# Dense experts on one core: the down projection as three f16 products instead of one f32 product

## Chip, cores and metric

The kernel runs on one core of a Trainium2 chip. The metric is the device time of one execution in microseconds. The four compute engines, TensorE (PE), VectorE (DVE), ScalarE (ACT) and GpSimd (POOL), and the sync engine (SP) that issues most transfers, run their own instruction queues in order, and wait for each other by semaphores.

## What is computed

The reference is a two-layer model on 16 sequences of 371 rows and 128 channels: a convolution over time, full attention, routed experts, windowed attention, causal attention with normalised queries, and last a layer of eight dense experts with a softmax gate. Only that last layer matters here:

```python
gate = jax.nn.softmax(y @ gate_W + gate_b, axis=-1)
hid = jax.nn.gelu(jnp.einsum('bnd,edf->bnef', y, W1) + b1)
eo = jnp.einsum('bnef,efd->bned', hid, W2) + b2
out = jnp.einsum('bned,bne->bnd', eo, gate)
```

Here d is 128, f is 512 and e is 8; all is f32.

## The kernel before

The program has phases with a barrier of all engines between them. The first does the convolution, attention and routing of all sequences, the second runs the routed experts over tiles of sorted rows (1185 to 1376 us of the profile), the third is layer 1 up to the gate (1380 to 2590 us), the fourth is the dense experts.

In the third phase two sequences are in flight, one for each slot. A planner with a table of costs (`WORK`) sets the order in which the slots' pieces follow each other in each engine's queue (`plan`, `in_order`). POOL's pieces there are `combine` (it gathers the routed experts' rows of a sequence from DRAM into `rows_in` by three indirect transfers), `bproj` (memsets of the margins) and `bheads` (some subtractions of the attention). In `combine` of sequence 0, POOL also calls `expert_weights(pool, 1)` (L568 to L577): the weights `W1` land in the tile `down` (128 partitions x 4096 f32), are cast to `up_hi` (f16), the rest is subtracted into `up_lo` (f16), and then `W2` lands in `down` and stays as f32. Behind it in POOL's queue stands the gather of sequence 1. DVE adds those rows in L1656.

The fourth phase, from L1718, takes sequence and expert together as step n = 0 to 127. Each engine has its loop:

- PE: `up(n)` makes the hidden values of step n in four chunks of 128 features x 371 rows, each in one PSUM bank, by three f16 products (`up_hi` with `yT_hi`, `up_hi` with `yT_lo`, `up_lo` with `yT_hi`; L1767 to L1769). Then `down_to(n - 1)` (L1771) makes the down projection of the step before from the four chunks of `d.hid`, in f32, one product for each chunk. `rows_out` (L1781), once a sequence, adds the bias by the gate and turns the sum back into rows.
- ACT: for each chunk the gelu out of PSUM into `d.hid` (f32, L1813). There are two sets of buffers, used by n % 2.
- DVE: multiplies the down projection (in PSUM) with the gate of that expert (L1837, called gating below), and once a sequence adds the result to `h_all` (`add_rows`).
- POOL: adds the gated values of the experts up (L1852 for the first of a sequence, L1855 for the others).
- SP: fetches `yT` and the gate of a sequence and stores the output.

A weight or a value `x` is split as `x_hi` = f16(x) and `x_lo` = f16(x - x_hi); a product of two such numbers is made of three f16 products, without the one of the two low parts.

Of the kernel before, what the change touches and what calls it, by code (L numbers as in the profile page):

```python
# [9 lines left out]
F16 = mybir.dt.float16  # L10
# [10 lines left out]
TP = NT * P  # L21
# [226 lines left out]
def tower(nc, w, out):  # L248
    with ExitStack() as ctx:
# [176 lines left out]
        def table(parts, shape, dt=F32):  # L426
# [12 lines left out]
        Table.expert, Table.row, Table.tail = table(1, [ROUTED], I32), table(1, [ROUTED], I32), table(1, [E], I32)  # L439

        experts = {n: signal("experts_" + n) for n in """tables_ready tails_zeroed rowsT_psum rowsT_hi rowsT_lo
            hid_psum gelu_done hidT_psum hidT_ready down_psum down_ready zeros_set gated summed out_psum h_ready
            h_stored""".split()}
        numbers = [x.num for x in experts.values()]
        experts_range = range(numbers[0], numbers[-1] + 1)
# [9 lines left out]
        for q in SLOTS:  # L455
            d = Dense()
            halves.append(d)
            at = 0
            arena = slots[q].arena
            d.gateB = arena[:, at:at + E * T].rearrange("p (e n) -> p e n", e=E)  # L460
            at += E * T
            d.hid = arena[:, at:at + FC * T].rearrange("p (c n) -> p c n", c=FC)
            at += FC * T
            d.yT_hi, d.yT_lo = (arena[:, a:a + TP // 2].bitcast(F16)[:, 0:T] for a in (at, at + TP // 2))
            at += TP
            d.gated, d.acc = arena[:, at:at + T], arena[:, at + T:at + 2 * T]
            at += 2 * T
            d.gateT = arena[0:E, at:at + T]
            at += T
            assert at <= ARENA  # L470
# [90 lines left out]
        def next_phase():  # L561
# [3 lines left out]
            nc.gpsimd.sem_clear(experts_range)  # L565
            nc.all_engine_barrier()

        def expert_weights(pool, f):  # L568

            g = nc.gpsimd  # L570
            g.dma_start(flat(down[:]), flat(w[f"m{f}_W1"])).then_inc(expert_loaded, 16)
            pool.wait_ge(expert_loaded, 32 * f + 16)
            g.tensor_copy(flat(up_hi[:]), flat(down[:])).then_inc(up_made, 1)
            pool.wait_ge(up_made, 2 * f + 1)
            g.tensor_tensor(flat(up_lo[:]), flat(down[:]), flat(up_hi[:]), ALU.subtract).then_inc(up_made, 1)
            pool.wait_ge(up_made, 2 * f + 2)
            g.dma_start(flat(down[:]), flat(w[f"m{f}_W2"])).then_inc(expert_loaded, 16)  # L577


        runs = runs_of(COUNT_A)  # L580
# [522 lines left out]
        with nc.Block() as block:  # L1103
# [574 lines left out]
            @block.gpsimd  # L1678
            def _(pool):
                g = nc.gpsimd  # L1680

                def combine(z):
                    if z.k:
                        pool.wait_ge(z.s["combined"], z.at("combined", 0))
                    for t in range(NT):
                        g.indirect_dma_start(
                            out=z.rows_in[0:ROWS[t], t, :], out_offset=None, in_=sorted_y,
                            in_offset=bass.IndirectOffsetOnAxis(ap=place_i[0:ROWS[t], z.seq, t:t + 1], axis=0))\
                            .then_inc(z.gathered, 16)
                    if z.seq == 0:  # L1690
                        expert_weights(pool, 1)
                    yield

                def bproj(z):
                    pool.wait_ge(z.s["hn_ready"], z.at("hn_ready", 1))
                    for x in (z.k1_hi, z.k1_lo):
                        g.memset(x[:, :, 0:HALF], 0.0)
                        g.memset(x[:, :, HALF + TP:], 0.0)
                    g.memset(z.V1_lo[:, :, :, D1:], 0.0)
                    g.memset(z.V1_hi[:, :, :, D1:], 1.0)  # L1700
                    g.memset(z.Mexp[:], 0.0).then_inc(z.s["margins_set"], 1)
                    yield

                def bheads(z):
                    for t in range(NT):
                        u = 4 * t + 3
                        pool.wait_ge(z.s["p_hi"], z.at("p_hi", u + 1))
                        g.tensor_tensor(z.P1_lo[:, u % RING, :], z.P1f[:, u % 2, :], z.P1_hi[:, u % RING, :], ALU.subtract)\  # L1708
                            .then_inc(z.s["p_lo_pool"], 1)
                        yield  # L1710

                stages = {"combine": combine, "bproj": bproj, "bheads": bheads}
                in_order("POOL", stages, runs, LAYER1, order)
                pool.wait_ge(expert_loaded, 64)
        next_phase()


        with nc.Block() as block:  # L1718
# [35 lines left out]
            @block.tensor  # L1754
            def _(pe):
                mm = nc.tensor.matmul

                def up(n):
                    seq, e = divmod(n, E)
                    d = halves[seq % 2]  # L1760
                    if e == 0:
                        pe.wait_ge(d.y_loaded, 32 * (seq // 2 + 1))
                    for c in range(FC):
                        if n:
                            pe.wait_ge(s["gelu_done"], FC * (n - 1) + c + 1)
                        to = hid_bank(n, c)
                        mm(to, up_hi[:, e, tile(c)], d.yT_hi, start=True, stop=False)  # L1767
                        mm(to, up_hi[:, e, tile(c)], d.yT_lo, start=False, stop=False)  # L1768
                        mm(to, up_lo[:, e, tile(c)], d.yT_hi, start=False, stop=True).then_inc(s["hid_psum"], 1)  # L1769

                def down_to(n):  # L1771
                    e = n % E
                    d = halves[n % 2]
                    if n >= 2:
                        pe.wait_ge(s["gated"], n - 1)
                    for c in range(FC):
                        pe.wait_ge(s["gelu_done"], FC * n + c + 1)
                        i = mm(bank[:, 4 + n % 2, 0:T], down[:, e, c, :], d.hid[:, c, :], start=c == 0, stop=c == FC - 1)  # L1778
                    i.then_inc(s["down_psum"], 1)

                def rows_out(seq):  # L1781

                    d = halves[seq % 2]
                    pe.wait_ge(d.gateT_loaded, 16 * (seq // 2 + 1))
                    pe.wait_ge(s["summed"], E * (seq + 1))
                    if seq >= 2:
                        pe.wait_ge(s["h_ready"], seq - 1)
                    for t in range(NT):
                        to = bank[0:ROWS[t], 6 + seq % 2, tile(t)]
                        at = slice(P * t, P * t + ROWS[t])  # L1790
                        mm(to, d.gateT[:, at], res["m1_b2"][:], start=True, stop=False)  # L1791
                        i = mm(to, d.acc[:, at], ident[:], start=False, stop=True)  # L1792
                    i.then_inc(s["out_psum"], 1)

                LAG = 3
                for n in range(N + LAG):
                    if n < N:
                        up(n)
                    if 1 <= n <= N:
                        down_to(n - 1)  # L1800
                    if n >= E + LAG - 1 and (n - LAG + 1) % E == 0:
                        rows_out((n - LAG + 1) // E - 1)

            @block.scalar
            def _(act):
                for n in range(N):
                    seq, e = divmod(n, E)
                    d = halves[n % 2]
                    for c in range(FC):
                        act.wait_ge(s["hid_psum"], FC * n + c + 1)  # L1810
                        if n >= 2 and c == 0:
                            act.wait_ge(s["down_psum"], n - 1)
                        nc.scalar.activation(d.hid[:, c, :], hid_bank(n, c), ACT.Gelu_apprx_tanh,  # L1813
                                             bias=res["m1_b1"][:, e, c:c + 1]).then_inc(s["gelu_done"], 1)

            @block.vector
            def _(dve):
# [8 lines left out]
                    i.then_inc(s["h_ready"], 1)  # L1826

                LAG = 3
                for n in range(N + LAG):
                    if n < N:  # L1830
                        seq, e = divmod(n, E)
                        if e == 0:
                            dve.wait_ge(halves[seq % 2].gateB_loaded, 16 * (seq // 2 + 1))
                        dve.wait_ge(s["down_psum"], n + 1)
                        if n >= 2:
                            dve.wait_ge(s["summed"], n - 1)
                        v.tensor_tensor(halves[n % 2].gated, bank[:, 4 + n % 2, 0:T], halves[seq % 2].gateB[:, e, :], ALU.mult)\  # L1837
                            .then_inc(s["gated"], 1)
                    if n >= E + LAG - 1 and (n - LAG + 1) % E == 0:
                        add_rows((n - LAG + 1) // E - 1)  # L1840

            @block.gpsimd
            def _(pool):
                g = nc.gpsimd
                for n in range(N):
                    seq, e = divmod(n, E)
                    d = halves[seq % 2]
                    pool.wait_ge(s["gated"], n + 1)
# [69 lines left out]
```

## Time and profile before

| | us |
|---|---|
| median of 3 runs (3212.08 to 3222.25) | 3220.26 |
| the profiled execution | 3208.84 |
| its span, first to last instruction | 3206.7 |
| PE busy in the span | 2423.5 (76%) |
| DVE busy | 1620.1 (51%) |
| ACT busy | 1073.2 (33%) |
| POOL busy | 309.0 (10%) |
| chain that ended last: the f32 down projection, L1778 | 10% of the span |

The profile is of one execution. Busy shares over the span are means over phases with different limits, so the table tells only where to look. In the last phase PE is busy throughout; in layer 1 DVE is busy three quarters of the time and PE somewhat less; at the start of layer 1 all wait for POOL. The matmuls' ends are modelled, so that consecutive starts, rather than durations, give PE's pace. The trace shows an f32 product as two records.

### The profile page before, as it was taken

What the parts mean: (1) busy time and instruction counts of PE and PEld (TensorE: products, weight loads), DVE (VectorE), ACT (ScalarE), POOL (GpSimd) and SP (SyncE); (2) the same over time, 40 slices, a digit from 0 to 9 for tenths busy, and PEclk for the clock granted to TensorE, in tenths of its full rate; (3) what the DMA queues carried; (4) which work ended last, traced back from release to release, by engine and by line L of the source; (5) the groups of instructions that cost most, each with busy time, mean ns of one, the idle gap of its engine ahead of it and who ended that gap; (6) DMA issues with size and microseconds to landing.
All of it is one profiled execution on the core that took longest, in us unless ns stands there. A gap on an engine that the chain in (4) does not pass through costs nothing. (4 is left out here: it accounts for less than half of the span.)

```text
span 3206.7 us, 37616 instructions
## 1 busy us (share of the span) xinstructions
PE 2423.5 (76%) x13420; PEld 1364.9 (43%) x13420; DVE 1620.1 (51%) x4593; ACT 1073.2 (33%) x2295; POOL 309.0 (10%) x396
## 2 busy tenths in 40 slices
PE   3876777777777748946757667767677679999999
PEld 1433333333333325624334344444343346666665
DVE  6354554434454523437777777777777721111111
ACT  3443334343443322312222223222222234444443
POOL 1000000000000000021011101010101001111111
PEclk8878777788887768967667676666666679999999
DMA  4011111111110001110000000000000011111110
GB/s 121 18 34 34 26 27 26 27 25 25 35 34 22 23 20 45 46 63 6 11 8 8 13 3 13 6 13 4 13 8 8 6 49 48 51 64 54 48 48 29
DMA packets 65317, 93.48 MB, mean 29 GB/s; under 512 B 15056, under 2 KB 59148, under 8 KB 61550
## 3 DMA queue, kind: packets, MB, share of 16 engines
q1 hardware_dynamic: 60462, 76.58, 8.7%
q0 software_dynamic: 4672, 14.51, 1.4%
q8 instruction: 110, 1.80, 0.2%
q14 instruction: 73, 0.60, 0.1%
HBM read 61.07 MB, written 14.02 MB: 23 GB/s over the span
## 5 line engine op out<-in xcount | busy, mean ns | idle before, releaser
L1813 ACT ACTIVATE s_arena<-bank,s_m_b 128x371 f32<-128x371 f32 x512 | 254.8, 571 | 344.1 <-PE bank L1769 344.1
L1778 PE MATMUL bank<-s_arena,s_down 128*128 128x371 f32 x1024 | 340.7, 474 | 0.0
L1837 DVE TENSOR_TENSOR s_arena<-bank,s_arena 128x371 f32<-128x371 f32 x128 | 69.7, 545 | 531.2 <-PE bank L1778 531.2
L717 PE MATMUL bank<-s_arena,s_V 128*65 128x371 f32 (+1 forms) x768 | 269.0, 486 | 2.6 <-ACT s_arena L807 2.6
L1778 PEld LDWEIGHTS bank<-s_arena,s_down 128*128 128x128 f32 x1024 | 190.1, 190 | 102.4
L887 DVE TENSOR_REDUCE s_Mx<-bank 128x2 f32<-128x742 f32 x192 | 170.5, 924 | 73.9 <-PE bank L686 71.8
L1395 ACT ACTIVATE s_arena<-bank 96x512 f32<-96x512 f32 x192 | 113.8, 593 | 176.9 <-PE bank L1225 134.6
L1767 PE MATMUL bank<-s_arena,s_up_hi 128*128 128x371 f16 x512 | 165.0, 322 | 7.3 <-DMA s_arena<-yT_lo_all 7.3
L707 PE MATMUL bank<-s_arena 128*128 128x371 f16 x384 | 138.0, 360 | 42.2 <-ACT s_arena L790 42.2
L803 ACT ACTIVATE s_arena<-bank 128x371 f32<-128x371 f32 x384 | 160.4, 475 | 25.8 <-PE bank L708 17.2
L1769 PE MATMUL bank<-s_arena,s_up_lo 128*128 128x371 f16 x512 | 165.1, 323 | 0.0
L1768 PE MATMUL bank<-s_arena,s_up_hi 128*128 128x371 f16 x512 | 165.0, 322 | 0.0
L1148 PE MATMUL bank<-s_c_ident,s_hn 128*128 128x128 f32 x96 | 27.9, 426 | 180.7 <-DVE s_hn L1499 109.2
L686 PE MATMUL bank<-s_arena 64*128 64x371 f16 x384 | 117.4, 414 | 50.9 <-DVE s_Mx L887 41.0
L717 PEld LDWEIGHTS bank<-s_arena,s_V 128*65 128x65 f32 (+1 forms) x768 | 108.3, 142 | 111.4 <-issue 99.8
L940 POOL DMA_INDIRECT sorted_x<-s_hn,s_place_i x48 | 50.2, 1046 | 1087.0 <-DVE s_place_i L925 1077.3
L828 DVE TENSOR_TENSOR s_arena<-bank,s_arena 64x384 f16<-64x384 f32 x128 | 71.2, 556 | 164.3 <-ACT s_arena L779 160.9
L779 ACT ACTIVATE s_arena<-bank 64x384 f16<-64x384 f32 x256 | 124.3, 486 | 71.8 <-PE bank L626 66.1
L1467 DVE TENSOR_TENSOR s_arena<-s_arena 96x512 f16<-96x512 f32 (+3 forms) x240 | 141.6, 590 | 8.3
L1575 DVE CAST s_arena<-s_arena 96x512 f16<-96x512 f32 x192 | 89.8, 468 | 96.7 <-PE bank L1139 62.9
L708 PE MATMUL bank<-s_arena,s_KB 73*128 73x371 f16 x384 | 138.2, 361 | 0.0
L1708 POOL TENSOR_TENSOR s_arena<-s_arena 96x512 f16<-96x512 f32 x48 | 55.4, 1155 | 844.3 <-DVE s_arena L1575 844.3
(334 smaller groups left out, 5178.0 us busy)
## 6 DMA issues: line engine op xcount, KB each, us to landing
s_arena<-gateT_all SPq DMA_DIRECT2D x16, 1484.0 KB, 6.4
s_arena<-s_arena SPq DMA_DIRECT2D x160, 96.0 KB, 2.0
s_arena<-parts_all SPq DMA_DIRECT2D x16, 742.0 KB, 5.8
s_down<-in_m_W POOLq DMA_DIRECT2D x4, 2048.0 KB, 8.6
s_arena<-sorted_x SPq DMA_DIRECT2D x54, 64.0 KB, 1.8
sorted_y<-s_arena SPq DMA_DIRECT2D x54, 64.0 KB, 1.5
s_rows_in<-in_x SPq DMA_DIRECT2D x16, 187.5 KB, 2.4
out<-s_h_all SPq DMA_DIRECT2D x32, 64.0 KB
```

The costliest lines, as they stand in the source:

```text
L707: mm(bank[:, z.b + t, 0:T], z.KS[:, i, tile(t)], z.QS[:, i, 0:T], start=True, stop=False)
L708: mm(bank[:, z.b + t, 0:T], z.KB[:, i, tile(t)], z.QB[0:D0 + H0 + 1, i, 0:T], start=False, stop=True)\
L717: n = mm(bank[0:D0 + 1, z.b + 3, 0:T], z.V[0:ROWS[k], k, hd, :], z.P[0:ROWS[k], hd % 2, k, :], start=k == 0, stop=k == NT - 1)
L779: fn((z.KS if i % 2 else z.QS)[0:D0, 2 * (i // 2) + a, :], bank[D0 * a:D0 * a + D0, z.b + i % 4, 0:TP], ACT.Copy).then_inc(z.s["qk_hi"], 1)
L803: fn(z.P[:, i % 2, t, :], bank[:, z.b + t, 0:T], ACT.Exp, scale=ROOT).then_inc(s["exp_done"], 1)
L887: v.tensor_reduce(z.Mx[:, 2 * i:2 * i + 2], bank[:, b:b + 2, 0:T], AX, ALU.max)\
L1467: return v.tensor_tensor(to, x, high, ALU.subtract)
L1767: mm(to, up_hi[:, e, tile(c)], d.yT_hi, start=True, stop=False)
L1768: mm(to, up_hi[:, e, tile(c)], d.yT_lo, start=False, stop=False)
L1769: mm(to, up_lo[:, e, tile(c)], d.yT_hi, start=False, stop=True).then_inc(s["hid_psum"], 1)
L1778: i = mm(bank[:, 4 + n % 2, 0:T], down[:, e, c, :], d.hid[:, c, :], start=c == 0, stop=c == FC - 1)
L1813: nc.scalar.activation(d.hid[:, c, :], hid_bank(n, c), ACT.Gelu_apprx_tanh, bias=res["m1_b1"][:, e, c:c + 1]).then_inc(s["gelu_done"], 1)
```

## The change

The down projection becomes three f16 products. For this the gelu results and the weights `W2` are split:

- POOL casts each chunk of `d.hid` to `d.hid_hi`; DVE subtracts into `d.hid_lo` (both are new f16 tiles in the arena). Both do this for step n + 1 ahead of their own work on step n.
- PE waits for `hid_hi` ahead of the first and for `hid_lo` ahead of the third product of each chunk.
- ACT, ahead of a gelu into a buffer, waits until `hid_lo` of two steps before is made (before: until the down projection of two steps before is made).
- `W2` is loaded expert by expert, 256 KB each, into the tile `Wo`, which the first phase has done with, and split into two f16 halves of `down`. This is in `expert_weights(pool, 1)`, at its old place.

```diff
+        down_hi, down_lo = (down[:, E // 2 * i:E // 2 * i + E // 2, :, :].rearrange("p e c n -> p (e c n)").bitcast(F16)
+                            .rearrange("p (e c n) -> p e c n", e=E, c=FC) for i in range(2))
...
-            g.dma_start(flat(down[:]), flat(w[f"m{f}_W2"])).then_inc(expert_loaded, 16)
+            if f == 0:
+                g.dma_start(flat(down[:]), flat(w["m0_W2"])).then_inc(expert_loaded, 16)
+                return
+            land = res["Wo"][:]
+            for e in range(E):
+                g.dma_start(flat(land), flat(w["m1_W2"][:, e])).then_inc(expert_loaded, 16)
+                pool.wait_ge(expert_loaded, 64 + 16 * e)
+                g.tensor_copy(flat(down_hi[:, e]), flat(land)).then_inc(up_made, 1)
+                pool.wait_ge(up_made, 5 + 2 * e)
+                g.tensor_tensor(flat(down_lo[:, e]), flat(land), flat(down_hi[:, e]), ALU.subtract).then_inc(up_made, 1)
+                pool.wait_ge(up_made, 6 + 2 * e)
...
-                pool.wait_ge(expert_loaded, 64)
+                pool.wait_ge(up_made, 4 + 2 * E)
...
+                    to = bank[:, 4 + n % 2, 0:T]
                     for c in range(FC):
-                        pe.wait_ge(s["gelu_done"], FC * n + c + 1)
-                        i = mm(bank[:, 4 + n % 2, 0:T], down[:, e, c, :], d.hid[:, c, :], start=c == 0, stop=c == FC - 1)
+                        pe.wait_ge(s["hid_hi"], FC * n + c + 1)
+                        mm(to, down_hi[:, e, c, :], d.hid_hi[:, c, :], start=c == 0, stop=False)
+                        mm(to, down_lo[:, e, c, :], d.hid_hi[:, c, :], start=False, stop=False)
+                        pe.wait_ge(s["hid_lo"], FC * n + c + 1)
+                        i = mm(to, down_hi[:, e, c, :], d.hid_lo[:, c, :], start=False, stop=c == FC - 1)
...
-                        if n >= 2 and c == 0:
-                            act.wait_ge(s["down_psum"], n - 1)
+                        if n >= 2:
+                            act.wait_ge(s["hid_lo"], FC * (n - 2) + c + 1)
...
-                for n in range(N + LAG):
-                    if n < N:
+                for n in range(-1, N + LAG):
+                    if n + 1 < N:
+                        d = halves[(n + 1) % 2]
+                        for c in range(FC):
+                            dve.wait_ge(s["hid_hi"], FC * (n + 1) + c + 1)
+                            v.tensor_tensor(d.hid_lo[:, c, :], d.hid[:, c, :], d.hid_hi[:, c, :], ALU.subtract)\
+                                .then_inc(s["hid_lo"], 1)
+                    if 0 <= n < N:
...
-                for n in range(N):
+                for n in range(-1, N):
+                    if n + 1 < N:
+                        d = halves[(n + 1) % 2]
+                        for c in range(FC):
+                            pool.wait_ge(s["gelu_done"], FC * (n + 1) + c + 1)
+                            if n >= 1 and c == 0:
+                                pool.wait_ge(s["down_psum"], n)
+                            g.tensor_copy(d.hid_hi[:, c, :], d.hid[:, c, :]).then_inc(s["hid_hi"], 1)
+                    if n < 0:
+                        continue
```

Below are two places where instructions move, each as it stands before and after. First POOL's queue at the start of layer 1, before (`s_down` is the weights' tile, `s_rows_in` the gathered rows; the first two rows are the gather of sequence 0, the last two that of sequence 1):

```order
L1686 DMA s_rows_in<-sorted_y,s_place_i 128x128 x2
L1686 DMA s_rows_in<-sorted_y,s_place_i 115x128
L571 DMA s_down<-in_m_W 128x4096
L573 CAST s_up_hi<-s_down 128x4096 [waits expert_loaded]
L575 TENSOR_TENSOR s_up_lo<-s_down,s_up_hi 128x4096 [waits up_made]
L577 DMA s_down<-in_m_W 128x4096 [waits up_made]
L1686 DMA s_rows_in<-sorted_y,s_place_i 128x128 x2
L1686 DMA s_rows_in<-sorted_y,s_place_i 115x128
```

The same place after:

```order
L577 DMA s_down<-in_m_W 128x4096
L579 CAST s_up_hi<-s_down 128x4096 [waits expert_loaded]
L581 TENSOR_TENSOR s_up_lo<-s_down,s_up_hi 128x4096 [waits up_made]
L588 DMA s_Wo<-in_m_W 128x512 [waits up_made]
L590 CAST s_down<-s_Wo 128x512 [waits expert_loaded]
L592 TENSOR_TENSOR s_down<-s_Wo,s_down 128x512 [waits up_made]
```

The last three rows stand there eight times, one after the other, and then the gather of sequence 1 (now L1702) follows. In the place of one transfer there are eight of them, eight casts and eight subtractions, all of them ahead of that gather.

Second, DVE's queue in the dense-expert phase, from its first instruction, before (`s_arena` holds the phase's tiles, `bank` is PSUM):

```order
L1837 TENSOR_TENSOR s_arena<-bank,s_arena 128x371 [waits experts_down_psum,gateB_loaded0]
L1837 TENSOR_TENSOR s_arena<-bank,s_arena 128x371 [waits experts_down_psum]
L1837 TENSOR_TENSOR s_arena<-bank,s_arena 128x371 [waits experts_summed,experts_down_psum] x6
L1837 TENSOR_TENSOR s_arena<-bank,s_arena 128x371 [waits experts_summed,experts_down_psum,gateB_loaded1]
L1837 TENSOR_TENSOR s_arena<-bank,s_arena 128x371 [waits experts_summed,experts_down_psum] x2
L1824 TENSOR_TENSOR s_h_all<-bank,s_h_all 128x128 [waits experts_out_psum]
```

The same place after:

```order
L1854 TENSOR_TENSOR s_arena<-s_arena 128x371 [waits experts_hid_hi] x8
L1863 TENSOR_TENSOR s_arena<-bank,s_arena 128x371 [waits experts_down_psum,gateB_loaded0]
L1854 TENSOR_TENSOR s_arena<-s_arena 128x371 [waits experts_hid_hi] x4
L1863 TENSOR_TENSOR s_arena<-bank,s_arena 128x371 [waits experts_down_psum]
L1854 TENSOR_TENSOR s_arena<-s_arena 128x371 [waits experts_hid_hi] x4
```

Four subtractions of the next step (L1854, both inputs in `s_arena`) now stand ahead of every gating. On POOL it is alike: four casts of the next step (L1878) stand ahead of every add, the first of the four waiting for the down projection of the step before last too.

## Rows read from the trace of the kernel before

**Rows 1.** Busy time by stretch: us, then PE, PEld, DVE, ACT, POOL, granted clock, DMA share, GB/s

```profile
2700.00:2800.00 100.00, 100.00 (x459) 61.00 (x458) 12.62 (x27) 42.16 (x86) 16.67 (x21) 1.00 0.12 39
652.40:686.50 34.10, 23.87 (x109) 12.36 (x107) 19.32 (x33) 14.11 (x31) 0.00 (x0) 0.90 0.20 47
```

**Rows 2.** Timeline of PE, dense experts: start us, us, engine line op, tiles, count

```profile
2597.03 0.49 PE L1767 MATMUL bank<-s_arena,s_up_hi 128*128 128x371 f16 x1 [7.29 <-DMA s_arena<-yT_lo_all]
...
2901.00 2.66 PE L1778 MATMUL bank<-s_arena,s_down 128*128 128x371 f32 x8
2903.50 0.32 PE L1767 MATMUL bank<-s_arena,s_up_hi 128*128 128x371 f16 x1
...
2905.39 2.66 PE L1778 MATMUL bank<-s_arena,s_down 128*128 128x371 f32 x8
...
3201.72 0.75 PE L1792 MATMUL bank<-s_c_ident,s_arena 128*115 128x128 f32 x2
```

**Rows 3.** Timeline of DVE and POOL, dense experts

```profile
2903.76 0.54 DVE L1837 TENSOR_TENSOR s_arena<-bank,s_arena 128x371 f32<-128x371 f32 x1 [3.90 <-PE bank L1778]
...
2904.37 0.49 POOL L1852 COPY s_arena<-s_arena 128x371 f32<-128x371 f32 x1 [3.59 <-DVE s_arena L1837]
2908.72 0.84 POOL L1855 TENSOR_TENSOR s_arena<-s_arena 128x371 f32<-128x371 f32 x1 [3.86 <-DVE s_arena L1837]
```

**Rows 4.** Timeline, start of layer 1; in brackets idle time before and its releaser

```profile
1396.11 7.92 POOL L575 TENSOR_TENSOR s_up_lo<-s_down,s_up_hi 128x4096 f16<-128x4096 f32 x1
1404.32 0.58 POOL L577 DMA_DIRECT2D s_down<-in_m_W  x1 [0.30 <-POOL s_up_lo L575]
1405.20 1.02 POOL L1686 DMA_INDIRECT s_rows_in<-sorted_y,s_place_i  x1 [0.30 <-issue]
...
1408.98 0.17 POOL L1697 MEMSET s_arena<- 128x64 f16 x1
1409.07 0.17 POOL L1698 MEMSET s_arena<- 128x64 f16 x1
...
1413.51 0.88 DVE L1656 SCALAR_TENSOR_TENSOR s_h_all<-s_rows_in,s_top_all,s_h_all 128x128 f32<-128x128 f32 x3 [22.56 <-DMA s_rows_in<-sorted_y,s_place_i]
...
1418.57 0.90 PE L1148 MATMUL bank<-s_c_ident,s_hn 128*128 128x128 f32 x3 [26.66 <-DVE s_hn L1499]
```

**Rows 5.** Line L535, a subtraction on DVE: count, ns min/median/max, first and last start, forms

```profile
L535 DVE TENSOR_TENSOR s_Wp_lo<-s_arena,s_Wp_hi x1: 272/272/272, 26.4 to 26.4; 128x128 f16<-128x128 f32 x1
L535 DVE TENSOR_TENSOR s_Wqkv_lo<-s_arena,s_Wqkv_hi x1: 540/540/540, 26.6 to 26.6; 128x384 f16<-128x384 f32 x1
```

**Rows 6.** Timeline of POOL and DVE in the first phase

```profile
37.17 3.59 POOL L573 CAST s_up_hi<-s_down 128x4096 f16<-128x4096 f32 x1 [7.96 <-DMA s_down<-in_m_W]
37.92 2.87 DVE L856 TENSOR_SCALAR s_ve<-s_mv 128x3 f32<-128x3 f32 x1
40.85 7.93 POOL L575 TENSOR_TENSOR s_up_lo<-s_down,s_up_hi 128x4096 f16<-128x4096 f32 x1
...
52.23 0.17 DVE L856 TENSOR_SCALAR s_ve<-s_mv 128x3 f32<-128x3 f32 x1
```

**Rows 7.** Timeline of POOL and DVE, layer 1

```profile
1596.77 1.01 DVE L1467 TENSOR_TENSOR s_arena<-bank,s_arena 128x384 f32<-128x384 f32 x2
1596.94 1.15 POOL L1708 TENSOR_TENSOR s_arena<-s_arena 96x512 f16<-96x512 f32 x1 [12.48 <-DVE s_arena L1575]
...
1643.16 1.27 POOL L1708 TENSOR_TENSOR s_arena<-s_arena 96x512 f16<-96x512 f32 x1 [30.79 <-DVE s_arena L1575]
1643.45 1.52 DVE L1467 TENSOR_TENSOR s_arena<-s_arena 96x512 f16<-96x512 f32 x1
```

**Rows 8.** DMA issues by line: count, KB each, median us from issue to landing

```profile
s_down<-in_m_W POOLq DMA_DIRECT2D x4, 2048.0 KB, 8.6
...
s_rows_in<-in_x SPq DMA_DIRECT2D x16, 187.5 KB, 2.4
...
s_arena<-in_Wk SPq DMA_DIRECT2D x1, 256.0 KB, 3.5
```

More of the change, by code:

```diff
@@ L441, in tower @@
         experts = {n: signal("experts_" + n) for n in """tables_ready tails_zeroed rowsT_psum rowsT_hi rowsT_lo
-            hid_psum gelu_done hidT_psum hidT_ready down_psum down_ready zeros_set gated summed out_psum h_ready
+            hid_psum gelu_done hid_hi hid_lo hidT_psum hidT_ready down_psum down_ready zeros_set gated summed out_psum h_ready
             h_stored""".split()}
@@ L463, in tower @@
             at += FC * T
+            d.hid_hi, d.hid_lo = (arena[:, a:a + FC * TP // 2].bitcast(F16).rearrange("p (c n) -> p c n", c=FC)[:, :, 0:T]
+                                  for a in (at, at + FC * TP // 2))
+            at += FC * TP
             d.yT_hi, d.yT_lo = (arena[:, a:a + TP // 2].bitcast(F16)[:, 0:T] for a in (at, at + TP // 2))
```

## The prediction

> **What bounds the kernel now.** I read the table by stretch first. In the dense-expert stage (2597 to 3203 us) PE is busy all of the time at the full granted clock, 1.00, that is its 2.4 GHz level, while DVE, ACT and POOL work 13, 42 and 17 us in 100 [rows 1]. So here the length of PE's work is the length of the stage. The engine timeline then gives one expert step: twelve f16 products of the up projection start from 2903.50 and the down projection starts at 2905.39, so 1.89 us; before it the down projection runs from 2901.00 to 2903.50, so 2.50 us, in eight records (each f32 product is two) [rows 2]. One step is 4.39 us, 128 of them 562 us; from 2597.03 to 3202.47 the stage takes 605 us [rows 2], so 43 are left for the sixteen row sums and the two ends, at most 2.7 for a row sum. The others finish early: DVE's gating takes 0.54 us, POOL's add 0.84 [rows 3].
>
> The second place is the start of layer 1, where POOL loads and splits the weights of these experts. PE idles 26.66 us there, because DVE waits 22.56 us for the second sequence's gathered rows, and POOL issues that gather only behind the weights [rows 4]. Nothing else has work there: whatever lengthens POOL's run lengthens the kernel.
>
> **The change, part by part.**
>
> *Down projection.* Eight f32 records go, twelve f16 products come, of the same shape as the up projection's: 1.89 instead of 2.50 us [rows 2]. If PE stays the bound that is 0.61 x 128 = 78 us less. It needs 3.78 us a step from PE, plus at most 2.7/8 = 0.34 for the row sums, 4.12 in the mean.
>
> *The split.* POOL gets four casts a step ahead of its add, DVE four subtractions ahead of its gating. No 371-wide cast on POOL stands in the trace; the f32 copy of that shape takes 0.49 [rows 3] and the 4096-wide cast 3.59 [rows 6], 0.83 ns an element, so a 371-wide cast is 0.31 (its elements alone) to 0.49; I take 0.49, the row of the same shape. DVE's subtraction of an f16 from an f32 tensor, both in SBUF, takes 0.54 for 384 elements and 0.27 for 128 [rows 5], so 0.53 for 371. The gelu sets keep their pace of one chunk in 0.47, which PE gives.
>
> *What this split waits for.* In both queues the order closes a ring: casts of step n+1, then DVE's four subtractions, then its gating of step n, then POOL's add of step n, then casts of n+2. PE runs a step ahead, so it does not enter. If the two engines ran freely side by side, the ring would be: 0.49 + 3 x 0.41 for the casts (POOL starts an instruction about 0.08 before the last ends, by the memsets at 1408.98 and 1409.07, 0.17 each [rows 4]), 0.07 to the signal (2904.30 to 2904.37 [rows 3]), 0.53 for the last subtraction, 0.46 for the gating, 0.07, and 0.84 - 0.08 for the add: 3.6 us, less than PE's 3.78. Then PE would remain the bound.
>
> But the trace shows that they do not run side by side. During POOL's 3.59 us cast, a DVE instruction on three columns takes 2.87 instead of 0.17 and ends at 40.79, with the cast (40.76) [rows 6]. The very subtraction that is to be used, L1467 with both inputs in SBUF, starts at 1643.45 behind a POOL instruction that ends at 1644.43, takes 1.52, and ends 0.54 after it, with 512 elements [rows 7]. With one input in PSUM nothing is seen: two at 1596.77 under a POOL instruction take 1.01 together [rows 7]. So gating is free, subtractions and POOL's work take turns. A subtraction that has waited costs 0.40 from POOL's end (371/512 of 0.54), a cast that has waited at least its elements, 0.31, at most 0.49; I take 0.35.
>
> The Trainium skill, page "SBUF — State Buffer", section "Who interferes with whom", says the same as a rule: a VectorE instruction with two SBUF inputs contends with a GpSimd instruction that reads SBUF, and whichever issues first holds the shared ports for the whole instruction. The rows above agree; by that rule the ring below holds, without it the 3.6 us ring does.
>
> Ring with turns: the second cast has begun before the first subtraction's signal, so it goes first, and from then on they alternate. Casts 0.49 and 0.41 (0.90); subtraction 0.40 (1.30), cast 0.35, subtraction 0.40, cast 0.35, subtraction 0.40 (2.80); the last subtraction 0.45 (3.25); gating 0.46 (3.71); signal 0.07, add 0.84, overlap -0.08: 4.54. Every eighth add is a copy of 0.49, so 4.50 in the mean. 128 x 4.50 = 576, and an estimated 9 to fill and drain (the first up projection, its gelu and casts, the last gating, add and row sum): 585 against 605 now. The sixteen row sums vanish beside POOL and DVE, since 4.12 is less than 4.50. If POOL starts nothing early, two places gain 0.08 each: 4.66, 605, no gain. I take the middle, **-10 us**. So most of PE's 78 us goes into a new bound.
>
> *The load.* One 2 MB transfer becomes eight of 256 KB, each landing in the space of Wo, cast, subtracted, and only then the next, all ahead of the second gather. A round: landing 2.65 (2.4 for 187.5 KB, 8.6 for 2 MB, in line [rows 8]); cast 0.49 + 141 x 0.83 ns = 0.61; 0.09 between (40.76 to 40.85 [rows 6]); subtraction 1.15, that of 512 elements [rows 7]; 0.30 to the next issue (1404.03 to 1404.32 [rows 4]): 4.80. Eight are 38.4, less the 0.88 from the old issue to the gather (1404.32 to 1405.20 [rows 4]): **+37.5 us**. The bounds of the landing are 2.4 (187.5 KB) and 3.5 (256 KB among others at the start) [rows 8]: +35 to +44. What would hide it is work of sequence 0, but DVE has the second sequence's rows next in its order, and it is idle for 22.56 us already [rows 4]. POOL's wait at the end of layer 1, now for the split weights, is met long before.
>
> *PE's clock.* PE will wait about 0.4 us a step. In a stretch with PE busy 23.87 of 34.10 us the granted clock was 0.90 [rows 1], so I cost it at nothing, with the other end below.
>
> Sum: -10 + 37.5 = +27. Against the profiled execution, 3208.84, that is 3236. Its time lies 11.4 below the median of the runs shown, 3220.26, so against the median 3247. I forecast the median, **3247**; its own range, by the bounds of load and ring, 3232 to 3265.
>
> **The rivals.**
>
> *DVE and POOL work side by side* (the change is then faster). PE stays the bound, -78 + 37.5 = -41, 3179. It decides wherever the ring falls under (605 - 37.5 - 9)/128 = 4.36 us. Against it: the cast at 37.17 and the L1467 row at 1643.45; for it: the change's subtractions are short, and both rows have a long POOL instruction ahead.
>
> *POOL keeps its turn* while its next cast is already queued, and DVE's subtractions follow after all four: 1.72 + 0.40 + 3 x 0.45 + 0.46 + 0.07 + 0.76 = 4.76, mean 4.72, stage 613, +8 + 37.5 = +45, 3266. No row shows two POOL instructions in a row with DVE waiting.
>
> *Each subtraction gets in before the next cast.* If POOL takes longer from one instruction to the next than DVE to the signal: rounds of 0.07 + 0.53 + 0.35 behind the first cast, last subtraction done at 3.94, ring 5.19, stage 673, +68 + 37.5 = +105, 3325. The 0.09 us on POOL between a cast and the subtraction that needs it, at 40.76 [rows 6], speak for it, the memsets against.
>
> *PE's clock falls.* With gaps in its work it spends part of the stage at the 1.2 GHz level, where a product takes twice as long and a step 7.6 us. Each tenth of the stage so spent would cost 0.1 x 128 x 3.1 = 40 us, 3287. The row with PE busy at 70% and clock 0.90 speaks against much of it.
>
> **How the numbers follow.** Forecast 0.53, POOL keeps its turn 0.17, subtraction first 0.10, clock 0.07, side by side 0.13. The range 3205 to 3310 leaves out side by side and most of subtraction first, 0.2. About 0.3%, 10 us, is what a measurement of this kernel can tell from no change. Faster by more: 0.14 (side by side, and a little of a ring with cheap turns). Within: 0.08, where load and ring both come out at their low ends. Slower: 0.78.
>
> **What would show it.** Down products of 0.16 us each, but PE waiting for the subtraction on DVE and busy under 95% in the dense stage; subtractions of 0.8 us in place of 0.53, casts of 0.49 twice and then longer; POOL and DVE taking turns with no overlap; a step of about 4.5 us with row sums that cost nothing. PE's idle time at the start of layer 1 of 64 us in place of 26.66. It is wrong if the subtractions take 0.53 under POOL's casts, if DVE's wait for the second rows does not grow, or if the clock is under 1.00 in the stage.

## The result

The changed kernel takes 3241.58 us (median of five runs, 3235.85 to 3243.55) against 3217.77 for the kernel before (3208.56 to 3222.25): a ratio of 1.0075, 95% interval 1.0054 to 1.0096. That is +23.8 us; the forecast was +27 and 3247. The profiled execution took 3241.84 us, its span is 3240.0.

The spans can be taken apart at two marks, the gather of the second sequence and PE's first product of the dense stage.

| stretch (us) | before | after | difference | forecast |
|---|---|---|---|---|
| weights made, to second gather | 1404.32 to 1405.20 | 1409.66 to 1451.26 | +40.7 | +37.5 |
| dense stage, first product to last | 2597.03 to 3202.47 | 2647.18 to 3235.78 | -16.8 | -10 |
| all else | | | +9.4 | 0 |

The last row is code that the change leaves alone (the first two phases, and layer 1 from the second gather on). The profiled execution of before lies 9 us under its median, so this row is mostly a matter of which execution was profiled; the two rows above it sum to +23.9, and the medians differ by 23.8.

**Start of layer 1.** The timeline of POOL there (start, length, both in us, engine, line, operation; in brackets the idle time before and what ended it), to be held against [rows 4]:

```profile
1401.45 7.92 POOL L581 TENSOR_TENSOR s_up_lo<-s_down,s_up_hi 128x4096 f16<-128x4096 f32 x1
1409.66 0.60 POOL L588 DMA_DIRECT2D s_Wo<-in_m_W  x1 [0.30 <-POOL s_up_lo L581]
...
1414.93 0.55 POOL L588 DMA_DIRECT2D s_Wo<-in_m_W  x1 [0.30 <-POOL s_down L592]
1417.98 0.60 POOL L590 CAST s_down<-s_Wo 128x512 f16<-128x512 f32 x1 [2.49 <-DMA s_Wo<-in_m_W]
1418.66 1.15 POOL L592 TENSOR_TENSOR s_down<-s_Wo,s_down 128x512 f16<-128x512 f32 x1
1420.11 0.55 POOL L588 DMA_DIRECT2D s_Wo<-in_m_W  x1 [0.30 <-POOL s_down L592]
...
1451.26 1.01 POOL L1702 DMA_INDIRECT s_rows_in<-sorted_y,s_place_i  x1 [0.27 <-POOL s_down L592]
```

The timeline of DVE in the same place:

```profile
1457.01 0.88 DVE L1672 SCALAR_TENSOR_TENSOR s_h_all<-s_rows_in,s_top_all,s_h_all 128x128 f32<-128x128 f32 x3 [59.98 <-DMA s_rows_in<-sorted_y,s_place_i]
```

And that of PE:

```profile
1462.06 0.90 PE L1164 MATMUL bank<-s_c_ident,s_hn 128*128 128x128 f32 x3 [64.08 <-DVE s_hn L1515]
```

One round goes from 1414.93 to 1420.11, 5.18 us, and POOL is idle for half of it, waiting for the landing. DVE waits 59.98 us for the second sequence's rows in place of 22.56, PE 64.08 in place of 26.66.

**Dense stage.** First by stretch (length, busy time of PE, weight loads, DVE, ACT, POOL, granted clock, DMA share, GB/s), as [rows 1]:

```profile
2800.00:2900.00 100.00, 96.70 (x566) 53.06 (x564) 72.16 (x120) 43.70 (x88) 69.64 (x110) 1.00 0.18 58
```

PE issues 566 products in 100 us. At the 3.78 us that 24 of them take when nothing is waited for (runs 2 and 4 below), that is 89 us of work, so the 96.70 overstates it (the ends are modelled). DVE went from 13 to 72, POOL from 17 to 70. The granted clock is 1.00, the 2.4 GHz level, as before.

Then one turn of the ring. The timeline of POOL in the changed kernel, taken in small pieces so that each instruction has its row:

```profile
2902.24 0.84 POOL L1890 TENSOR_TENSOR s_arena<-s_arena 128x371 f32<-128x371 f32 x1 [1.38 <-DVE s_arena L1863]
2903.03 0.50 POOL L1878 CAST s_arena<-s_arena 128x371 f16<-128x371 f32 x1
2903.46 0.50 POOL L1878 CAST s_arena<-s_arena 128x371 f16<-128x371 f32 x1
2903.90 0.81 POOL L1878 CAST s_arena<-s_arena 128x371 f16<-128x371 f32 x1
2904.66 0.80 POOL L1878 CAST s_arena<-s_arena 128x371 f16<-128x371 f32 x1
2906.84 0.84 POOL L1890 TENSOR_TENSOR s_arena<-s_arena 128x371 f32<-128x371 f32 x1 [1.39 <-DVE s_arena L1863]
```

DVE in the same turn:

```profile
2903.56 0.80 DVE L1854 TENSOR_TENSOR s_arena<-s_arena 128x371 f16<-128x371 f32 x1 [1.40 <-POOL s_arena L1878]
2904.27 0.83 DVE L1854 TENSOR_TENSOR s_arena<-s_arena 128x371 f16<-128x371 f32 x1
2905.02 0.83 DVE L1854 TENSOR_TENSOR s_arena<-s_arena 128x371 f16<-128x371 f32 x1
2905.78 0.54 DVE L1854 TENSOR_TENSOR s_arena<-s_arena 128x371 f16<-128x371 f32 x1
2906.23 0.53 DVE L1863 TENSOR_TENSOR s_arena<-bank,s_arena 128x371 f32<-128x371 f32 x1
```

Lay the ends on one line: cast 2903.96, subtraction 2904.36, cast 2904.71, subtraction 2905.10, cast 2905.46, subtraction 2905.85. Each follows the other engine's end by 0.35 to 0.40 us, whatever its own row says of its length: the rows begin when an instruction is issued, and the 0.80 to 0.83 hold the wait for the turn. The last subtraction has no cast beside it and takes 0.54. From add to add, 2902.24 to 2906.84, it is 4.60 us. Over the stage a turn is 4.60 seven times in eight and 4.26 where the add is the copy of a sequence's first expert, 4.55 in the mean.

The groups of instructions by line (busy us and mean ns of one; idle time before, with its releaser) say the same of the whole stage:

```profile
L1854 DVE TENSOR_TENSOR s_arena<-s_arena 128x371 f16<-128x371 f32 x512 | 352.1, 747 | 172.4 <-POOL s_arena L1878 172.4
L1878 POOL CAST s_arena<-s_arena 128x371 f16<-128x371 f32 x512 | 311.4, 651 | 59.2 <-ACT s_arena L1833 59.2
L1890 POOL TENSOR_TENSOR s_arena<-s_arena 128x371 f32<-128x371 f32 x112 | 94.2, 841 | 154.1 <-DVE s_arena L1863 154.1
L1798 PEld LDWEIGHTS bank<-s_arena,s_down 128*128 128x128 f16 x512 | 49.5, 97 | 129.7 <-DVE s_arena L1854 116.1 <-issue 0.2
```

DVE waits for POOL's casts, POOL's adds for DVE's gating, and PE for the subtractions. The chain that ended last, which ran through the f32 products before, now lies on POOL (the page's shares of the span by engine):

```profile
POOL 11%; issue 7%; PE 0%; DMA 0%; POOLq 0%; DVE 0%; ACT 0%; SPq 0%; DVEq 0%
```

DVE's share of the ring is not named there; the chain has it as "issue". Only the timeline shows that the 1.39 us ahead of each add, from the last cast's end at 2905.46, are DVE's third and fourth subtraction and its gating.

### The profile page after: what moved, and what is told of

It is laid out like the page before. It is cut to its first block and busy times, and to the rows that moved or that the text cites. A ratio compares the mean times of both kernels' runs of the same rounds, so it can differ in the third digit from the quotient of the medians.

```text
span 3240.0 us, 40191 instructions
## 1 busy us (share of the span) xinstructions
PE 2408.7 (74%) x13932; PEld 1316.4 (41%) x13932; DVE 1965.8 (61%) x5105; ACT 1072.0 (33%) x2295; POOL 629.2 (19%) x931
## 5 line engine op out<-in xcount | busy, mean ns | idle before, releaser
L1854 DVE TENSOR_TENSOR s_arena<-s_arena 128x371 f16<-128x371 f32 x512 | 352.1, 747 | 172.4 <-POOL s_arena L1878 172.4
L1878 POOL CAST s_arena<-s_arena 128x371 f16<-128x371 f32 x512 | 311.4, 651 | 59.2 <-ACT s_arena L1833 59.2
L1798 PE MATMUL bank<-s_arena,s_down 128*128 128x371 f16 x512 | 167.4, 327 | 20.3 <-DVE s_arena L1854 0.3
L1795 PE MATMUL bank<-s_arena,s_down 128*128 128x371 f16 x512 | 164.9, 322 | 1.6 <-POOL s_arena L1878 1.6
L1796 PE MATMUL bank<-s_arena,s_down 128*128 128x371 f16 x512 | 164.9, 322 | 0.0
L1591 DVE CAST s_arena<-s_arena 96x512 f16<-96x512 f32 x192 | 96.3, 502 | 93.2 <-PE bank L1155 58.9
## 6 DMA issues: line engine op xcount, KB each, us to landing
s_rows_in<-in_x SPq DMA_DIRECT2D x16, 187.5 KB, 2.4
```

Source lines behind the costliest of these rows:

```text
L1795: mm(to, down_hi[:, e, c, :], d.hid_hi[:, c, :], start=c == 0, stop=False)
L1796: mm(to, down_lo[:, e, c, :], d.hid_hi[:, c, :], start=False, stop=False)
L1798: i = mm(to, down_hi[:, e, c, :], d.hid_lo[:, c, :], start=False, stop=c == FC - 1)
L1854: v.tensor_tensor(d.hid_lo[:, c, :], d.hid[:, c, :], d.hid_hi[:, c, :], ALU.subtract)\
L1878: g.tensor_copy(d.hid_hi[:, c, :], d.hid[:, c, :]).then_inc(s["hid_hi"], 1)
```

## The experiments

The forecast has two steps to be tested: that the load lies on the path with all its length, and that the dense stage is set by a ring of POOL and DVE in which subtractions and POOL's work take turns at the SBUF. The rivals: the load stands only where something would wait anyway; the ring is long by its order and signals alone; PE's own waits are the bound.

**1. The load spread over later sequences.** `expert_weights` stops behind the first weights; the rest becomes a function for one expert, called behind the gathers of nine sequences, which splits what has landed and starts the next transfer:

```diff
                     if z.seq == 0:
                         expert_weights(pool, 1)
+                    if 2 <= z.seq <= 2 + E:
+                        expert_down(pool, z.seq - 2)
                     yield
```

> The changed kernel, but the second weights are no longer loaded and split in one run ahead of the second sequence's gather: POOL issues the transfer of expert e behind the gathers of sequence e+2 and splits it behind the gathers of sequence e+3. Theory (the load lies wholly on the path): DVE's idle time ahead of the second sequence's rows falls from 60 us to about 20, PE's from 64 to about 25, and the kernel takes about 40 us less than the changed one, 3201 us, that is 16 us less than the kernel before (the dense stage's gain alone). Rival 1 (the 41 us only stand where other work would have waited anyway, and the same time is lost later): no change, 3241. Rival 2 (eight splits of 1.75 us each take the SBUF from DVE in later sequences, where DVE is the busiest engine): 8 x 1.75 = 14 us come back, 3215. The dense stage stays at 588 us.

Measured: 3195.83 us (3195.09 to 3201.06) beside 3214.86 for the kernel before, ratio 0.995 [0.9936, 0.9963]. Before stands 2.9 lower in these runs than in those of the result, so against the changed kernel it is -42.8 us by the differences to before. DVE's timeline at the second sequence in this run:

```profile
1409.65 0.88 DVE L1679 SCALAR_TENSOR_TENSOR s_h_all<-s_rows_in,s_top_all,s_h_all 128x128 f32<-128x128 f32 x3 [19.01 <-DMA s_rows_in<-sorted_y,s_place_i]
```

The idle time is 19.01 us in place of 59.98, so 41 us are gone, and the dense stage is as it was (2601.43 to 3189.19, 587.8). The load's 41 us lay on the path with all their length. Eight splits beside later sequences cost too little to be seen: from the second gather to the dense stage it is 1197.5 us here and 1195.9 in the changed kernel, and the kernels with the same code there (before, after, runs 2 to 4) take from 1191.8 to 1197.6. What is left, -19 us against before, is mostly the dense stage's gain (605.4 to 587.8).

**2. One input of the subtraction in PSUM.** The instruction keeps its place, its width and its waits:

```diff
+                v.memset(bank[:, 7, 400:401], 0.0).then_inc(s["zeros_set"], 1)
+                dve.wait_ge(s["zeros_set"], 1)
...
-                            v.tensor_tensor(d.hid_lo[:, c, :], d.hid[:, c, :], d.hid_hi[:, c, :], ALU.subtract)\
+                            v.tensor_tensor(d.hid_lo[:, c, :], bank[:, 7, 400:401].to_broadcast([P, T]), d.hid_hi[:, c, :], ALU.subtract)\
```

The row sums of all sequences use PSUM bank 6, so that bank 7 is free for the column.

> The changed kernel, but each of DVE's subtractions takes its first operand from one PSUM column of zeros, read 371 times, in place of the gelu result in SBUF (so the low halves are minus the high ones, and the output is not the reference's; the row sums use one PSUM bank in turn in place of two). Order, counts and widths of all instructions stay. Theory (two SBUF inputs on DVE and POOL's work take turns): the subtractions take 0.53 us in place of 0.75, POOL's casts 0.49 each, the ring is 3.6 us, PE with 3.78 and row sums is the bound again, the dense stage takes about 128 x 4.12 + 9 = 536 us in place of 588.6, the kernel 3189 (52 less than the changed one). Rival (the ring is 4.6 us long by its order and signals alone): subtractions as long as before, dense stage 588, 3241. Rival (a PSUM operand is itself slower): subtractions over 0.6 us with casts at 0.49.

**3. The same column in SBUF.** One thing is changed back from run 2:

```diff
-                            v.tensor_tensor(d.hid_lo[:, c, :], bank[:, 7, 400:401].to_broadcast([P, T]), d.hid_hi[:, c, :], ALU.subtract)\
+                            v.tensor_tensor(d.hid_lo[:, c, :], d.hid[:, c, 0:1].to_broadcast([P, T]), d.hid_hi[:, c, :], ALU.subtract)\
```

> The counterpart of the run with the PSUM column, with one thing changed back: the subtraction's first operand, again one column read 371 times, lies in SBUF (the first column of the gelu chunk) in place of PSUM; the output is not the reference's here either. Theory (it is the second SBUF input that makes DVE and POOL take turns, not the gelu result being read or its 371 columns): subtractions 0.75 us and casts about 0.61 in the mean, ring 4.6, dense stage 588, the kernel as the changed one, 3241. Rival (one column costs nothing in SBUF, or the PSUM run was faster through its row sums or its zeros): as the PSUM run, dense 528, 3175.

Measured: with the column in PSUM 3175.05 us (3167.38 to 3176.6), ratio 0.9871 [0.9854, 0.9887]; with it in SBUF 3239.14 (3235.69 to 3242.33), ratio 1.0074 [1.0058, 1.0089], which is the changed kernel's 1.0075. The dense stage takes 527.7 us with PSUM, where 536 was expected, and 588.7 with SBUF. The two groups of instructions by line (busy us, mean ns, idle time before and its releaser) of the run with PSUM:

```profile
L1856 DVE TENSOR_TENSOR s_arena<-bank,s_arena 128x371 f16<-128x371 f32 x512 | 245.3, 541 | 199.7 <-POOL s_arena L1880 199.6
L1880 POOL CAST s_arena<-s_arena 128x371 f16<-128x371 f32 x512 | 236.3, 500 | 90.6 <-ACT s_arena L1833 90.6
```

The same two of the run with SBUF:

```profile
L1856 DVE TENSOR_TENSOR s_arena<-s_arena 128x371 f16<-128x371 f32 x512 | 352.2, 747 | 167.0 <-POOL s_arena L1880 167.0
L1880 POOL CAST s_arena<-s_arena 128x371 f16<-128x371 f32 x512 | 311.9, 652 | 58.1 <-ACT s_arena L1833 58.1
```

So nothing but the place of one operand decides: subtractions of 541 or 747 ns, casts of 500 or 652. The order, the signals and the queues are the same in both, and the rival that they alone make the ring long falls; so does the one that a PSUM operand is itself slower (541 ns, where it wanted over 600). Both runs leave out the true low halves, so they show what the place of an operand does, and not a kernel that has it there with the right result. In the run with PSUM the instructions overlap freely; two rows of POOL's timeline:

```profile
2904.14 0.50 POOL L1880 CAST s_arena<-s_arena 128x371 f16<-128x371 f32 x1
2904.58 0.50 POOL L1880 CAST s_arena<-s_arena 128x371 f16<-128x371 f32 x1
```

Two of DVE's in the same stretch:

```profile
2904.23 0.55 DVE L1856 TENSOR_TENSOR s_arena<-bank,s_arena 128x371 f16<-128x371 f32 x1 [1.40 <-POOL s_arena L1880]
2904.69 0.54 DVE L1856 TENSOR_TENSOR s_arena<-bank,s_arena 128x371 f16<-128x371 f32 x1
```

PE is the bound there, with no wait in a step, as the row by stretch of that run shows:

```profile
2800.00:2900.00 100.00, 100.00 (x626) 62.50 (x624) 60.83 (x131) 48.74 (x99) 63.14 (x122) 1.00 0.18 59
```

**4. The add one step later.** POOL's loop runs its casts two steps ahead of the add in place of one. All instructions and the sharing of SBUF stay; only the add no longer stands between a gating and the next casts:

```diff
-                for n in range(-1, N):
-                    if n + 1 < N:
-                        d = halves[(n + 1) % 2]
+                for n in range(-2, N):
+                    if n + 2 < N:
+                        d = halves[n % 2]
                         for c in range(FC):
-                            pool.wait_ge(s["gelu_done"], FC * (n + 1) + c + 1)
-                            if n >= 1 and c == 0:
-                                pool.wait_ge(s["down_psum"], n)
+                            pool.wait_ge(s["gelu_done"], FC * (n + 2) + c + 1)
+                            if n >= 0 and c == 0:
+                                pool.wait_ge(s["down_psum"], n + 1)
```

> The changed kernel, but POOL's add of an expert stands behind the casts of the expert after next, one step later in its order. All instructions stay, and so does the sharing of SBUF; only the ring casts - subtractions - gating - add - casts is cut, since the add no longer waits for a gating of the same step. Theory (the ring is the bound, and its add and gating stand in a row only by order): the add runs while DVE gates, POOL's and DVE's turns alone are about 4.60 - 0.46 - 0.07 = 4.07 us a step, about PE's 4.12; dense stage 128 x 4.2 + 9 = 547 us, kernel 3200 (41 less than the changed one). Rival 1 (PE's waits for each chunk's halves are the bound, the ring is only a consequence): dense stage unchanged, 3241. Rival 2 (turns lengthen because POOL now always has work queued): ring 4.4, dense 572, 3225.

Measured: 3178.68 us (3177.63 to 3183.96), ratio 0.9889 [0.9874, 0.9904], 60 us less than the changed kernel; the dense stage takes 528.8. I had expected 547, and 41 us less. By stretch:

```profile
2800.00:2900.00 100.00, 100.00 (x626) 62.48 (x625) 92.60 (x133) 49.15 (x100) 88.94 (x123) 1.00 0.19 61
```

The groups by line of the same run:

```profile
L1854 DVE TENSOR_TENSOR s_arena<-s_arena 128x371 f16<-128x371 f32 x512 | 422.2, 883 | 50.6 <-POOL s_arena L1878 50.6
L1878 POOL CAST s_arena<-s_arena 128x371 f16<-128x371 f32 x512 | 331.3, 685 | 116.5 <-ACT s_arena L1833 115.5
```

The turns are still there, and longer (883 ns for a subtraction, 685 for a cast), and cost nothing. Two adds of POOL in this run, one step apart:

```profile
2901.83 1.13 POOL L1890 TENSOR_TENSOR s_arena<-s_arena 128x371 f32<-128x371 f32 x1
...
2905.62 1.13 POOL L1890 TENSOR_TENSOR s_arena<-s_arena 128x371 f32<-128x371 f32 x1
```

The subtraction of DVE that the second one holds up:

```profile
2905.97 1.18 DVE L1854 TENSOR_TENSOR s_arena<-s_arena 128x371 f16<-128x371 f32 x1
```

The adds end at 2902.96 and 2906.75, so a full round of turns takes 3.79 us, where I had put down 4.07, and that is no more than PE takes: its step is 3.78 us, its own pace, and 6.25 where a row sum falls into it: 16 x 2.47 us. So it takes both, the turns and an order in which DVE's gating and POOL's add stand in a row with them. It also disposes of the rival that PE's waits are the bound: here PE has none. DVE shows 92.60 in 100, much of it waits for turns, so there is little room left.

**5. Both edits.**

> Both edits at once: the second weights loaded and split expert by expert over nine sequences, and POOL's add one step later. Theory: the two gains add, 40 + 41: 3160 us, 1.8% less than the kernel before. Rival: the gains overlap in one place and one of them is lost: 3200.

Measured: 3138.51 us (3134.31 to 3147.45), ratio 0.977 [0.9755, 0.9786]: 76.4 less than before and 100.2 less than the changed kernel, by the differences to before. The two gains, 42.8 and 60.0, add up to 102.8, 2.6 more than was measured. Load and ring are independent to within that. The 3160 expected was missed by 21, mostly because run 4's gain had been put down as 41 us.

**6. Both weights spread.** The first weights too are loaded and split in pieces of 256 KB, with the add one step later. The call in `combine` is gone, and two places of a sequence take a piece each, behind the gathers and behind the memsets:

```diff
-                    if z.seq == 0:
-                        expert_weights(pool, 1)
+                    if z.seq >= 2:
+                        expert_part(pool, 2 * z.seq - 4)
...
                     g.memset(z.Mexp[:], 0.0).then_inc(z.s["margins_set"], 1)
+                    if z.seq >= 2:
+                        expert_part(pool, 2 * z.seq - 3)
```

> The changed kernel with POOL's add one step later, and now both weights of the second layer's experts in 16 pieces of 256 KB: from the third sequence on, POOL issues one piece behind the gathers and one behind the memsets of a sequence, and splits it at the next such place. Nothing of the load is left ahead of the second gather, not even what the kernel before has there. Theory: beside the run with both edits, 3138, the 22 us go too for which DVE waits for the second sequence's rows in the kernel before; 16 splits of 1.75 us on POOL stand beside DVE's work of the later sequences and cost 3 us there, as eight of them cost 1.6: 3119 us, 3% less than the kernel before. Rival (splits behind the memsets hold up POOL's share of the attention heads): 16 x 1.75 = 28 us come back, 3140 or more.

Measured: 3124.13 us (3113.14 to 3126.95) beside 3213.38, ratio 0.9715 [0.9696, 0.9733], the fastest of all; 13 us less than run 5 by the differences to before, where 19 were expected. DVE's wait ahead of the second sequence fell from 18.22 us in run 5 to 9.92, by its timeline in this run:

```profile
1384.21 0.88 DVE L1677 SCALAR_TENSOR_TENSOR s_h_all<-s_rows_in,s_top_all,s_h_all 128x128 f32<-128x128 f32 x3 [9.92 <-DMA s_rows_in<-sorted_y,s_place_i]
```

From the first to the third gather it is 108.6 us in place of 126.5 in run 5, 18 less where 22 were expected; but from there to the dense stage 1100.8 in place of 1091.9, 9 more. The kernels that split nothing in that stretch (before, after, runs 2 to 4) take from 1087.8 to 1095.9 for the same code, so of the 9 about 5 stand clear of that spread, in one profiled execution. The 16 splits seem to cost more there than the 3 us that I gave them. Whether their turns at the SBUF or their place in POOL's queue do it was not tried.

## Why the prediction held

**The bound.** That PE's saving would not arrive held, and so did the reason. Of the 78 us that PE alone would give, run 4 gives 76.6 (605.4 to 528.8), with the same products. The changed kernel keeps 16.8 of them; 60 go into the ring.

**The ring.** Its order was right instruction by instruction: two casts, then subtraction and cast in turn, a last subtraction alone, gating, add. The terms: a waiting subtraction 0.39 after POOL's end (0.40 put down), a waiting cast 0.36 (0.35), a free cast 0.50 (0.49), from one cast to the next 0.43 (0.41), the last subtraction 0.47 (0.45), gating 0.44 (0.46), the signal 0.08 (0.07), add to next cast 0.79 (0.76). The sum is 4.60 for 4.54; the mean 4.55 for 4.50. 128 such turns are 582 us, so the two ends took about 6 where 9 had been put down.

**The size taken.** Worked out, the stage was 585 us and came out at 588.6. The step that was mis-sized is the one after it: I took -10, half way to a second ring of 4.66 us in which POOL starts nothing early. No row spoke for that ring, and the memsets of [rows 4] spoke against it. The stage gave -16.8; with -20, the value that the rows gave, the term would have missed by 3.2 us in place of 6.8.

**The turns.** The rule rested on two rows with long POOL instructions [rows 6, 7]; runs 2 and 3 show it for instructions of half a microsecond, and by the PSUM operand alone. The Trainium skill, page "SBUF — State Buffer", section "Who interferes with whom", says the same: a VectorE instruction with two SBUF inputs contends with GpSimd's reads, one with at most one SBUF input does not, outside the modes in which VectorE uses two ports (the page's 2-port perf modes). These runs agree with both halves, at 747 and 541 ns. Of the two rows only L1467 [rows 7] has two SBUF inputs: L856 [rows 6] reads one SBUF tensor and a constant and waits too, 2.87 us in place of 0.17. So that row was no evidence for the rule, two SBUF inputs do not seem to be the only case in which one engine waits for the other, and why L856 waits stays open.

**The load.** +37.5 was put down, +40.7 came. The cast (0.60 for 0.61), the subtraction (1.15) and the step to the next issue (0.30) were right. The landing was not: I drew a line between 187.5 KB on SP's queue and 2 MB on POOL's and read 2.65 us [rows 8]; POOL's eight transfers take 3.0, by the page's list of DMA issues (count, KB each, median us to landing):

```profile
s_Wo<-in_m_W POOLq DMA_DIRECT2D x8, 256.0 KB, 3.0
```

Eight times 0.35 is 2.8 of the 3.2 us. The two misses, 6.8 down and 3.2 up, partly cancel, which is luck: the time came out at 3241.6 for 3247, and 2.5 of these 5.4 us are the kernel before, whose median is 3217.77 with five runs and was 3220.26 with three. Two slips in the working change nothing: the line gives 2.63 for the landing, and -20 with +35 gives 3235 for the lower end of the forecast's own range, not 3232.

**The clock.** Costed at nothing, and it is 1.00 in the dense stage, in the kernel with waits (566 products in 100 us) as in those without (626). The rival of the 1.2 GHz level falls. But the row that it was dismissed by, 0.90 with PE busy 23.87 of 34.10 us [rows 1], was not the only one of its kind. By stretch, layer 1 of the kernel before:

```profile
1500.00:1600.00 100.00, 70.45 (x468) 39.87 (x469) 73.66 (x238) 27.32 (x68) 11.54 (x22) 0.61 0.05 13
```

The same share of PE's time goes with 0.61 there. So the rows left it open what the waits in the dense stage would do, and that they would cost nothing was in part luck; the changed kernel shows it, with 0.8 us of waits in a step of 4.60.

**The other rivals.** Side by side falls with the rows of 0.80 us; what it would have given as to the dense stage is run 2's 527.7, near the 527 of the forecast's -78. POOL keeps its turn falls: DVE's subtractions get in between casts although POOL's next is queued. That each subtraction gets in before the next cast falls for the first pair (the second cast ends at 2903.96, ahead of the first subtraction) and would have made the stage 673 us long.

**What was to show it.** The waits of 64 us on PE, the subtractions of 0.8 us, the two casts of 0.50 and then longer ones, and 4.5 us a step are all there. PE's busy share under 95% is not: 96.70 in 100. The count of products is what tells there, 566 in place of 626. That PE "runs a step ahead, so it does not enter" the ring held. The third product of each chunk does wait for its subtraction (116.1 us ahead of the weight loads), but that is the down projection of the step after the one that DVE then gates. The gating at 2906.23 is of the step before, and its last product stands in PE's timeline a turn earlier:

```profile
2901.79 0.32 PE L1798 MATMUL bank<-s_arena,s_down 128*128 128x371 f16 x1
```

It was done 4 us before the gating, which follows DVE's own last subtraction without a wait, so that the ring does not feel PE.

## What to carry over

Work that is split between VectorE and GpSimd is to be summed as one engine's where, as here, VectorE reads two SBUF operands and GpSimd reads SBUF too, each instruction at what it takes from the other engine's end (0.39 and 0.36 us) and not at the length of its row; with one of the two operands in PSUM both engines ran freely here. Where such a pair hands values to and fro, look in both queues for a ring through their orders before counting on the engine that was made faster: here one loop index, the add one step later, gave back 60 us. And a load that stands in a queue ahead of a gather that everything waits for, as here, costs its whole length however idle its engine is; in eight pieces behind later gathers it cost almost nothing, in sixteen some 5 to 9 us.

## What the runs showed of the hardware that I had not expected

- One f32 column read 371 times from SBUF makes the subtraction wait just as 371 columns do (747 ns both), so it is the operand's place that counts and not how much it reads.
- With the ring cut, DVE and POOL pass the SBUF to and fro for all of a 3.78 us step (a round of turns is 3.79), a subtraction takes 1.18 us beside an add of 1.13 (at 2905.97 and 2905.62 in run 4), and the stage is no slower than without any turns (528.8 and 527.7 us).
- A 256 KB transfer on POOL's queue took 3.0 us to land at the start of layer 1, where POOL, DVE and PE all wait for it, more than the 2.65 read between the 187.5 KB and the 2 MB rows; spread over later sequences (runs 1, 5 and 6) it takes 3.1.
